# Two transformer layers on one core: stores of the query and key parts issued by ScalarE instead of SyncE

## The chip, the cores and the metric

The kernel runs on one core of one Trainium2 chip. A core has five engines that run their own instruction streams: TensorE (PE in the profile; PEld is its weight load), VectorE (DVE), ScalarE (ACT), GpSimd (POOL) and SyncE (SP), which issues DMAs and computes nothing. They meet at semaphores. SBUF is the memory that the engines work in, PSUM holds TensorE's results, and DRAM is outside; 16 DMA engines move data between DRAM and SBUF. The metric is the device time of one execution in microseconds (us).

## What is computed

The input is one sequence of 2048 tokens with 256 features, in float32. Two layers follow each other; each adds the normalised output of a causal attention with 16 heads of 16 features and then the normalised output of a gated feed-forward block (int8 weights, 1024 inner features):

```python
x = x + _layernorm(_L0_attn_ref(_layernorm(x), ...))   # q and kv through low-rank projections with a layernorm
x = x + _layernorm(_L0_ffn_ref(_layernorm(x), ...))
x = x + _layernorm(_L1_attn_ref(_layernorm(x), ...))   # q, k, v from one matrix w_qkv
x = x + _layernorm(_L1_ffn_ref(_layernorm(x), ...))
```

In both attentions the scores are `q @ k.T` times a scale, masked above the diagonal, through a softmax, times `v`, and then through an output matrix. The scores need nearly float32 accuracy.

## The kernel before

One program, written engine by engine, with explicit semaphores; both layers run through the same code (`L` is 0 or 1). In each layer there is a projection, the attention in 16 steps, the output projection, and the feed-forward block. The change lies in the projection.

**Units.** The queries and keys of a layer are made in 16 units. A unit is 128 features by 512 tokens (a chunk `c`; there are four). In layer 0 the order is, for each chunk, keys' rotary rows (`kr`), queries (`q`, first half), keys' other rows (`kn`), and at the end the second halves of the queries of the four chunks. In layer 1 it is first half of queries, first half of keys for each chunk, and then the second halves. From unit 12 on in layer 0, and from unit 8 on in layer 1, TensorE also makes the values, in pairs of token tiles (`v_products`; two pairs a unit in layer 0, one in layer 1), and VectorE moves them out of PSUM (`v_value`, line 688).

**Parts.** So that bf16 matmuls give scores of nearly float32 accuracy, each unit is split into three bf16 parts, which stand in one of PB = 5 buffers of `parts`. Four engines take a share in each unit `u`: TensorE makes the product in one of four PSUM banks; ScalarE writes the top part (`split_hi`, line 519) once the store of unit `u - 5`, which used the same buffer, has landed; VectorE subtracts it (`unit_rem`, line 681, after the low part of unit `u - 2` is done); ScalarE casts the remainder to the middle part (`split_mid`, line 524); GpSimd makes the low part (`split_lo`, line 423). ScalarE's order is top part of `u`, then middle part of `u - 1`. VectorE runs in order too: remainder of `u`, then the values that belong to `u`.

**Stores and stacks.** Each unit's parts are stored in DRAM (384 KB, `unit_dram`). When all units of a chunk that heads 0 to 3 need are stored, six loads bring the parts of these heads back, laid out as the stacks that the score matmuls use: three loads of queries (line 329), whose source is repeated `n` times over the partitions (`broadcast_to([n, ...])`), and three of keys (line 340), 768 KB together. `load_stacks(0, c)` does that for chunk `c`. SyncE issues both: after the store of unit `CHUNK_UNITS * (c + 1) + 1` it waits in `parts_complete` until the chunk's stores have landed, then issues the six loads, and then goes on to the next store. The stacks of heads 4 to 7 (`load_stacks(1, c)`) are loaded after the first transposed score matmuls of the layer (`t_filled`).

**After the units.** ScalarE converts the int8 weights of the feed-forward block to bf16 (`convert_ffn`, line 513), and then takes its share in the attention, whose first exponentials (line 569) come after the first step's scores. The attention's order is written out by hand in the string `TURNS`: scores for the maxima (S), their transposed form (T), products with the values (PV). TensorE begins the scores when all 16 remainders and all values are done.

SyncE's and ScalarE's DMAs go to queues of their own (q1 and q10 in the profile), GpSimd's to q0.

Of the kernel before, what the change touches and what calls it, by code (L numbers as in the profile page):

```python
# [45 lines left out]
NCH = T // CH  # L46
# [24 lines left out]
PB = 5  # L71
# [65 lines left out]
def build_program(nc, D, out):  # L137
# [11 lines left out]
    with ExitStack() as ctx:  # L149
        def sb(name, shape, dt):  # L150
            return ctx.enter_context(nc.sbuf_tensor(name, shape, dt))

        def sem(name):
            return ctx.enter_context(nc.semaphore(name))
# [18 lines left out]
        parts = sb("parts", [P, PB, 3, CH], BF16)  # L173
# [65 lines left out]
        def Sems(stage, *names):  # L239

            return namedtuple(stage, names)(*[sem(f"{stage}_{n}") for n in names])
# [5 lines left out]
        proj = [Sems("proj0", *SPLIT, "rot", "down_ps", "down_sb", "stat", "var", "std", "rstd", "z", "zt_ps", "zq_sb",  # L247
                     "zkv_sb"), Sems("proj1", *SPLIT)]
        parts_stored = [[sem(f"parts_stored{L}{b}") for b in range(PB)] for L in range(2)]
# [15 lines left out]
        NU = 16  # L265
        VU = NT // 2
        EARLY = (12, 8)
        CHUNK_UNITS = (3, 2)
# [9 lines left out]
        def unit_dram(L, u):  # L278

            kind, m, c = UNITS[L][u]  # L280
            if kind == "qk":
                kind, m = ("q", m) if m < 2 else ("k", m - 2)
            if kind in ("kn", "kr"):
                d = slice(0, DN) if kind == "kn" else slice(DN, DH)
                return D["k_parts0"][c, :, d, :, :].rearrange("s d h t -> (d h) s t")
            return D["q_parts" if kind == "q" else "k_parts1"][m, c, :, :, :, :].rearrange("s d h t -> (d h) s t")
# [14 lines left out]
        def before(L, plan, u):  # L301
            return plan.get(u, []) if L == 0 else []
# [11 lines left out]
        @block.sync  # L314
        def _(sp):
            xin = D["x"].rearrange("(i p) c -> p i c", p=P)
            for g in range(4):
                sp.dma_start(X[:, 4 * g:4 * g + 4, :], xin[:, 4 * g:4 * g + 4, :]).then_inc(x_in[g], 16)

            for L in range(2):  # L320

                def load_queries(g, c):

                    h0 = g % 2 * HG
                    for first, n in STACK_RUNS:
                        rows_ = slice(first * DH, (first + n) * DH)
                        part = Q_PARTS[first]
                        src = D["q_parts"][g // 2, c, part:part + 1, :, h0:h0 + HG, :]
                        sp.dma_start(q_stack[rows_, g % 2, c, :, :].rearrange("p h t -> p (h t)"),
                                     src.rearrange("s d h t -> s d (h t)").broadcast_to([n, DH, HG * CH])  # L330
                                     ).then_inc(stack_in[g % 2][c], 16)

                def load_keys(g, c):

                    h0 = g % 2 * HG
                    for first, n in STACK_RUNS:
                        rows_ = slice(first * DH, (first + n) * DH)
                        src = (D["k_parts0"][c, 0:n, :, g * HG:(g + 1) * HG, :] if L == 0 else
                               D["k_parts1"][g // 2, c, 0:n, :, h0:h0 + HG, :])
                        sp.dma_start(k_stack[rows_, g % 2, c, :, :].rearrange("p h t -> p (h t)"),  # L340
                                     src.rearrange("s d h t -> s d (h t)")).then_inc(stack_in[g % 2][c], 16)

                def load_stacks(g, c):
                    load_queries(g, c)
                    load_keys(g, c)

                def parts_complete(n):

                    for b in range(PB):
                        sp.wait_ge(parts_stored[L][b], 16 * ((n - b + PB - 1) // PB))  # L350

                for u in range(NU):
                    sp.wait_ge(proj[L].lo, u + 1)
                    sp.dma_start(unit_dram(L, u), parts[:, u % PB, :, :]).then_inc(parts_stored[L][u % PB], 16)
                    for c in range(NCH):
                        if u == CHUNK_UNITS[L] * (c + 1) + 1:
                            parts_complete(u - 1)
                            load_stacks(0, c)
                parts_complete(NU)
                if L == 0:  # L360
                    sp.wait_ge(proj[L].v_ps, VU)
                else:
                    sp.wait_ge(ffn[0].down, NCH * NI)
                sp.wait_ge(s.t_filled, L * T_N + 1)
                for c in range(NCH):
                    load_stacks(1, c)
                for n, (g, Q) in enumerate(STEPS):
                    if g + 2 < NG:
                        sp.wait_ge(s.t_filled, L * T_N + LAST_T[n] + 1)
                        for c in range(NCH):  # L370
                            if c == Q:
                                load_queries(g + 2, c)
                            if n == LAST_KEY_STEP[g, c]:
                                load_keys(g + 2, c)

            for g in range(4):
                sp.wait_ge(turn[4].added, 4 * g + 4)
                sp.dma_start(out.rearrange("(i p) c -> p i c", p=P)[:, 4 * g:4 * g + 4, :],
                             X[:, 4 * g:4 * g + 4, :]).then_inc(out_stored, 16)
            sp.wait_ge(out_stored, 64)  # L380
# [103 lines left out]
        def _(act):  # L484
# [22 lines left out]
            def convert_ffn(L):  # L507
                act.wait_ge(wraw_in[L], 48)
                if L == 1:
                    act.wait_ge(ffn[0].down, NCH * NI)  # L510
                n = KC * INTER
                for k in range(3):
                    nc.scalar.copy(w_ffn[:, k * n:(k + 1) * n], w_raw[:, k * n:(k + 1) * n]).then_inc(wffn_done[L], 1)

            def split_hi(L, u):
                act.wait_ge(proj[L].u_ps, u + 1)
                if u >= PB:
                    act.wait_ge(parts_stored[L][u % PB], 16 * (u // PB))
                nc.scalar.activation(parts[:, u % PB, 0, :], ps[:, u % 4, :], ACT.Identity,  # L519
                                     bias=unit_bias(L, u)).then_inc(proj[L].hi, 1)  # L520

            def split_mid(L, u):
                act.wait_ge(proj[L].rem, u + 1)
                nc.scalar.copy(parts[:, u % PB, 1, :], rem[:, u % 2, :]).then_inc(proj[L].mid, 1)  # L524

            act.dma_start(ident[:], D["ident"]).then_inc(ident_in, 16)
            act.dma_start(cols[:], D["cols"]).then_inc(consts_in, 16)
            act.dma_start(ident_bf[:], D["ident_bf"]).then_inc(consts_in, 16)
# [3 lines left out]
            for L in range(2):  # L532
# [10 lines left out]
                def chunk_scalar(what, c):  # L543

                    p = proj[0]
                    if what == "sqrt":
                        act.wait_ge(p.stat, 2 * TPC * (c + 1))
                        bs = slice(TPC * c, TPC * (c + 1))
                        nc.scalar.activation(std[:, bs, :], mv[:, bs, :, 1], ACT.Sqrt, bias=eps[:]).then_inc(p.std, 1)
                    else:  # L550
                        act.wait_ge(p.zt_ps, c + 1)
                        nc.scalar.activation(cq_t[0:DQ, c * CH:(c + 1) * CH], ps[0:DQ, 6, :], ACT.Identity,
                                             scale=col("q_g", n=DQ), bias=col("q_b", n=DQ)).then_inc(p.zq_sb, 1)

                for u in range(NU):
                    for what, c in before(L, ACT_BEFORE, u):
                        chunk_scalar(what, c)
                    split_hi(L, u)
                    if u > 0:
                        split_mid(L, u - 1)  # L560
                split_mid(L, NU - 1)
                convert_ffn(L)

                for o in ORDER:
# [33 lines left out]
                for u in range(NCH * NI):  # L598
                    c, i = divmod(u, NI)
# [576 lines left out]
```

## Time and profile before

| | us |
|---|---|
| median of 3 runs (lowest, highest) | 1277.28 (1277.22, 1281.62) |
| profiled execution, its own time | 1275.28 |
| its span, first to last instruction | 1273.5 |
| projection of layer 0, first top part to first score | 30.4 to 86.0 |
| projection of layer 1, first top part to first score | 659.2 to 708.1 |
| TensorE, VectorE, ScalarE, GpSimd busy | 1164.4, 1049.9, 720.6, 334.7 |

The profile is one execution, recorded by the chip; times in it count from the first instruction. An engine's row gives its busy time. A row of a timeline is a run of like instructions with its start and its length, the instruction's line, what it writes and reads, and in brackets how long the engine was idle ahead of it and what ended that. The chain of waits goes back from the last instruction to what released it, and so names what the time hung on. "DMA share" is the mean busy share of the 16 DMA engines.

### The profile page before, as it was taken

The numbers are of one execution on the slowest core, as the hardware profiler recorded it, in microseconds if no ns is written. First come the engines' busy times: TensorE is split into PE (matmuls) and PEld (weight loads), VectorE is DVE, ScalarE is ACT, GpSimd is POOL, SyncE is SP. The second block draws the span as 40 slices with busy tenths as digits, with TensorE's granted clock in tenths as the row PEclk, the third lists the DMA queues.
The fourth block names the chain that finished last, engine by engine and source line by source line (L and its number), as shares of the span: only waits on it lengthen the run. The fifth ranks groups of instructions, "written<-read, shape, count | busy, mean of one in ns | idle before, by whom it ended". The sixth has DMA issues, their size and how long they took to land.

```text
span 1273.5 us, 35512 instructions
## 1 busy us (share of the span) xinstructions
PE 1164.4 (91%) x14872; PEld 586.6 (46%) x14872; DVE 1049.9 (82%) x2746; ACT 720.6 (57%) x919; POOL 334.7 (26%) x561
## 2 busy tenths in 40 slices
PE   5769999999999998799978789999999999987996
PEld 4432344544444543566645224455444445454664
DVE  7759999999999862878863899999999988558776
ACT  2441377767677886234342407777767778843332
POOL 2321211122111133433442212111231112424433
PEclk9976699999999999899999659999999999997998
DMA  5354000211100000000026320021120000000000
GB/s 173 121 160 109 25 15 15 64 28 37 43 3 2 3 4 3 18 16 1 1 77 190 85 87 15 15 56 28 30 58 4 3 3 3 4 1 2 17 18 33
DMA packets 31600, 49.95 MB, mean 39 GB/s; under 512 B 7245, under 2 KB 24143, under 8 KB 31431
## 3 DMA queue, kind: packets, MB, share of 16 engines
q1 hardware_dynamic: 25376, 41.95, 11.9%
q0 software_dynamic: 5488, 5.34, 1.4%
q8 instruction: 117, 1.92, 0.6%
q10 hardware_dynamic: 576, 0.39, 0.1%
q14 instruction: 43, 0.35, 0.1%
HBM read 32.56 MB, written 14.68 MB: 37 GB/s over the span
## 4 chain that ended last, share of the span: by engine, by line
PE 68%; DVE 19%; DMA 4%; ACT 3%; POOL 3%; issue 2%; SPq 1%; ACTq 0%; POOLq 0%; DVEq 0%
PE ps L887 65%; DVE m_tile L780 6%; DVE ps L782 3%; DMA k_parts<-parts 2%; DVE region_p L640 1%; DVE stats L627 1%; ACT region_p L569 1%; DMA q_parts<-parts 1%; PE ps L1034 1%; POOL q_stack L455 1%; DVE region_p L838 1%; PE ps L882 1%; DVE rem L681 1%; POOL parts L423 1%; DVE region_p L754 1%
## 5 line engine op out<-in xcount | busy, mean ns | idle before, releaser
L569 ACT ACTIVATE region_p<-ps 128x1024 f32<-128x1024 f32 (+3 forms) x640 | 541.4, 894 | 246.9 <-PE ps L887 243.4
L780 DVE TENSOR_REDUCE m_tile<-ps 128x1 f32<-128x512 f32 x768 | 501.3, 685 | 28.0 <-PE ps L887 22.5
L887 PE MATMUL ps<-k_stack,q_stack 96*32 96x512 bf16 (+3 forms) x5120 | 435.2, 375 | 21.4 <-DVE v_all L688 7.6
L887 PE MATMUL ps<-q_stack,k_stack 99*32 99x512 bf16 (+3 forms) x5120 | 350.5, 352 | 3.6 <-ACT region_p L569 2.2
L887 PE MATMUL ps<-region_p,v_all 128*17 128x512 f32 (+3 forms) x2560 | 292.8, 531 | 5.0 <-POOL region_p L460 4.8
L782 DVE CUSTOM_DVE_ANT_0 ps<-ps,causal 128x128 f32<-128x128 f32 (+3 forms) x512 | 248.7, 497 | 27.8 <-PE ps L887 26.3
L887 PEld LDWEIGHTS ps<-k_stack,q_stack 96*32 96x32 bf16 x5120 | 144.0, 96 | 256.5 <-DVE m_tile L780 104.0
L887 PEld LDWEIGHTS ps<-q_stack,k_stack 99*32 99x32 bf16 x5120 | 140.3, 98 | 153.3 <-issue 56.7
L460 POOL TENSOR_SCALAR_AFFINE_SELECT region_p<-region_p 128x512 f32<-128x512 f32 x128 | 81.1, 635 | 275.3 <-ACT region_p L569 269.7
L887 PE MATMUL ps<-region_a,w_ffn 128*128 128x512 f16 x512 | 125.8, 392 | 6.1 <-DVE region_a L672 5.2
L603 ACT ACTIVATE k_stack<-ps,cols 128x512 f32<-128x512 f32 x64 | 44.0, 688 | 129.9 <-PE ps L887 125.2
L472 POOL TENSOR_TENSOR y_chunk<-k_stack 128x512 bf16<-128x512 f32 x64 | 66.9, 1046 | 121.6 <-DVE k_stack L850 121.6
L455 POOL DMA_DIRECT2D q_stack<-m_rows x128 | 70.0, 553 | 107.4 <-DVE m_rows L796 104.3
L887 PEld LDWEIGHTS ps<-region_p,v_all 128*17 128x17 f32 x2560 | 70.8, 98 | 49.9 <-POOL region_p L460 9.6
L887 PE MATMUL ps<-w_ffn,k_stack 128*128 128x256 bf16 x512 | 87.4, 273 | 2.8 <-POOL y_chunk L472 2.8
L847 DVE SCALAR_TENSOR_TENSOR k_stack<-ps,cols,k_stack 128x512 f32<-128x512 f32 x64 | 47.4, 741 | 41.8 <-ACT k_stack L603 39.5
L887 PEld LDWEIGHTS ps<-region_a,w_ffn 128*128 128x128 bf16 x512 | 51.2, 100 | 59.0 <-issue 13.1
L442 POOL CAST m_parts<-neg_max 128x16 bf16<-128x16 f32 x32 | 6.3, 196 | 262.0 <-DVE neg_max L789 262.0
L782 DVE DVE_READ_ACCUMULATOR2_ANT m_tile<- 128x1 f32 x512 | 72.1, 141 | 0.0
L887 PE MATMUL ps<-w_ffn,y_chunk 128*128 128x256 bf16 x256 | 69.8, 273 | 0.0
L681 DVE SCALAR_TENSOR_TENSOR rem<-ps,cols,parts 128x512 f32<-128x512 f32 x32 | 23.7, 747 | 50.7 <-ACT parts L519 40.7
L423 POOL TENSOR_TENSOR parts<-rem,parts 128x512 bf16<-128x512 f32 x32 | 36.4, 1154 | 97.4 <-ACT parts L524 97.4
(93 smaller groups left out, 895.6 us busy)
## 6 DMA issues: line engine op xcount, KB each, us to landing
k_parts<-parts SPq DMA_DIRECT2D x16, 384.0 KB, 7.9
q_parts<-parts SPq DMA_DIRECT2D x16, 384.0 KB, 8.7
q_stack<-q_parts SPq DMA_DIRECT2D x32, 192.0 KB
k_stack<-k_parts SPq DMA_DIRECT2D x32, 192.0 KB
q_stack<-q_parts SPq DMA_DIRECT2D x32, 128.0 KB
k_stack<-k_parts SPq DMA_DIRECT2D x32, 128.0 KB
X<-in_x SPq DMA_DIRECT2D x4, 512.0 KB, 6.6
q_stack<-q_parts SPq DMA_DIRECT2D x32, 64.0 KB
```

The costliest lines, as they stand in the source:

```text
L423: nc.gpsimd.tensor_tensor(parts[:, u % PB, 2, :], rem[:, u % 2, :], parts[:, u % PB, 1, :], ALU.subtract).then_inc(proj[L].lo, 1)
L455: pool.dma_start(dst, src).then_inc(mrows_in[o.n % 2], 16)
L460: nc.gpsimd.affine_select(out=blk, in_=blk, compare_op=ALU.is_ge, fill=0.0, base=0, pattern=[[0, HG], [1, P]], channel_multiplier=-1).then ...
L472: nc.gpsimd.tensor_tensor(flo_r[:, u % 3, :], frem_r[:, u % 3, :], frem_hi[:, u % 3, :], ALU.subtract).then_inc(ffn[L].lo, 1)
L569: nc.scalar.activation(probs[:, o.j % SLOTS, 2 * o.hp:2 * o.hp + 2, o.off:CH], psT[:, o.k % 2, :, o.off:CH], ACT.Exp, scale=SCALE).then_in ...
L603: nc.scalar.activation(gate_r[:, u % 2, :], ps[:, u % 2, :], ACT.Silu, scale=col("s_gate", layer=L, at=i)).then_inc(f.gate, 1)
L627: nc.vector.bn_stats(stats[:, i, which, :], tiles[:, i, :]).then_inc(after, 1)
L681: nc.vector.scalar_tensor_tensor(rem[:, u % 2, :], ps[:, u % 4, :], unit_bias(L, u), parts[:, u % PB, 0, :], ALU.add, ALU.subtract).then_i ...
L780: nc.vector.tensor_reduce(maximum, scores, AX.X, ALU.max).then_inc(s.ring_free, 1)
L782: nc.vector.tensor_tensor_reduce(scores, scores, causal[:, CH - n:CH], 1.0, MASKED, ALU.add, ALU.max, maximum).then_inc(s.ring_free, 1)
L847: nc.vector.scalar_tensor_tensor(fuse_r[:, u % 3, :], ps[:, 2 + u % 2, :], col("s_up", layer=L, at=i), gate_r[:, u % 2, :], ALU.mult, ALU. ...
L887: return pe.matmul(o, a, b, start=first, stop=last)
```

## The change

The stores leave SyncE's program and go to ScalarE's. SyncE then has, for each chunk, only the wait for the chunk's stores and the six loads. ScalarE gets `store_parts(L, u)`: it waits for the low part of unit `u` and issues the store; in the loop it stands behind the top part of `u + 2` and the middle part of `u + 1`, and the last two stores stand behind the last middle part, ahead of the conversion of the weights. What is stored and loaded, and which buffers are used, stays as it is.

```diff
@@ block.sync
-                for u in range(NU):
-                    sp.wait_ge(proj[L].lo, u + 1)
-                    sp.dma_start(unit_dram(L, u), parts[:, u % PB, :, :]).then_inc(parts_stored[L][u % PB], 16)
-                    for c in range(NCH):
-                        if u == CHUNK_UNITS[L] * (c + 1) + 1:
-                            parts_complete(u - 1)
-                            load_stacks(0, c)
+                for c in range(NCH):
+                    parts_complete(CHUNK_UNITS[L] * (c + 1))
+                    load_stacks(0, c)
                 parts_complete(NU)
@@ block.scalar
+            def store_parts(L, u):
+                act.wait_ge(proj[L].lo, u + 1)
+                act.dma_start(unit_dram(L, u), parts[:, u % PB, :, :]).then_inc(parts_stored[L][u % PB], 16)
...
                     split_hi(L, u)
                     if u > 0:
                         split_mid(L, u - 1)
+                    if u > 1:
+                        store_parts(L, u - 2)
                 split_mid(L, NU - 1)
+                store_parts(L, NU - 2)
+                store_parts(L, NU - 1)
                 convert_ffn(L)
```

## Rows read from the trace of the kernel before

**Rows 1.** Chain of waits, 24 to 125 us: start, length, what.

```profile
56.58 8.10 DMA k_parts<-parts
```

**Rows 2.** Chain of waits, 640 to 740 us: shares by line, and one piece.

```profile
by line: PE ps L887 17.9%; DMA q_parts<-parts 14.2%; DMA k_parts<-parts 12.9%; DVE ps L782 12.0%; DVE m_tile L780 9.9%; SPq L329 6.3%; SPq L340 3.7%; POOL parts L423 3.2%; ACT region_a L503 3.0%; issue 2.4%; DVE rem L681 2.3%; ACT parts L51
...
670.74 9.98 DMA k_parts<-parts
```

**Rows 3.** Timeline of ScalarE, layer 0: start, length, instruction, idle before.

```profile
64.76 0.69 ACT L519 ACTIVATE parts<-ps,cols 128x512 bf16<-128x512 f32 x1 [4.37 <-DMA k_parts<-parts]
...
75.85 0.69 ACT L519 ACTIVATE parts<-ps,cols 128x512 bf16<-128x512 f32 x1 [7.16 <-DMA k_parts<-parts]
...
102.46 1.02 ACT L569 ACTIVATE region_p<-ps 128x1024 f32<-128x1024 f32 x1 [10.65 <-PE ps L887]
```

**Rows 4.** ScalarE: waits of the whole span (total, times, longest); timeline of layer 1.

```profile
ACT parts L519 <- DMA q_parts<-parts: 28.6, 5, 8.9
...
ACT parts L519 <- DMA k_parts<-parts: 11.5, 2, 7.2
...
661.23 0.68 ACT L519 ACTIVATE parts<-ps,cols 128x512 bf16<-128x512 f32 x1
...
662.32 0.69 ACT L519 ACTIVATE parts<-ps,cols 128x512 bf16<-128x512 f32 x1
...
679.85 0.69 ACT L519 ACTIVATE parts<-ps,cols 128x512 bf16<-128x512 f32 x1 [8.93 <-DMA q_parts<-parts]
```

**Rows 5.** Timeline of TensorE, layer 0.

```profile
60.49 4.66 PE L887 MATMUL ps<-q_stack,w_attn 85*128 85x512 f32 x6 [2.51 <-issue]
...
66.79 1.02 PE L887 MATMUL ps<-q_stack,w_attn 85*128 85x512 f32 x2
...
78.04 3.78 PE L887 MATMUL ps<-w_attn,q_stack 128*128 128x256 f32 x8 [5.32 <-DVE v_all L688]
...
86.03 0.51 PE L887 MATMUL ps<-k_stack,q_stack 96*32 96x128 bf16 x12 [1.36 <-DVE v_all L688]
```

**Rows 6.** Timeline of SyncE: issues of one chunk's six loads.

```profile
115.02 6.07 SPq L329 DMA_DIRECT2D q_stack<-q_parts  x3
121.13 1.58 SPq L340 DMA_DIRECT2D k_stack<-k_parts  x3
```

**Rows 7.** Issues by tensor, whole span, ns min/median/max; landings of the key stores.

```profile
L329 SPq DMA_DIRECT2D q_stack<-q_parts x96: 404/632/4757, 53.1 to 947.9; - x96
...
DMA to landing us min/median/max: 2.5/7.9/12.3
```

**Rows 8.** Windows: us, busy time and count of five engines, PEclk, DMA share, GB/s.

```profile
64.00:65.60 1.60, 1.60 (x5) 0.94 (x4) 0.12 (x1) 0.84 (x2) 0.00 (x0) 0.64 0.13 47
...
690.00:693.60 3.60, 3.46 (x13) 2.06 (x12) 2.38 (x6) 1.13 (x3) 2.27 (x2) 1.00 0.17 64
```

**Rows 9.** The page's DMA queues; timeline of ScalarE's own issues.

```profile
q10 hardware_dynamic: 576, 0.39, 0.1%
...
1.26 0.45 ACTq L527 DMA_DIRECT2D cols<-in_cols  x1
```

**Rows 10.** Timeline of TensorE, layer 1.

```profile
674.65 1.88 PE L887 MATMUL ps<-region_a,w_attn 128*128 128x512 f32 x4
...
678.09 1.88 PE L887 MATMUL ps<-region_a,w_attn 128*128 128x512 f32 x4
682.04 2.90 PE L887 MATMUL ps<-w_attn,region_a 128*128 128x256 f32 x8 [2.06 <-DVE v_all L688]
...
708.12 1.48 PE L887 MATMUL ps<-k_stack,q_stack 96*32 96x128 bf16 x20 [6.25 <-DVE v_all L688]
```

**Rows 11.** Timeline of GpSimd, layer 1.

```profile
667.15 2.27 POOL L423 TENSOR_TENSOR parts<-rem,parts 128x512 bf16<-128x512 f32 x2 [0.73 <-ACT parts L524]
```

**Rows 12.** Windows: from the first score to the third step, both layers.

```profile
86.03:112.60 26.57, 23.28 (x301) 8.14 (x301) 25.16 (x84) 11.76 (x13) 6.15 (x13) 0.68 0.49 109
708.12:734.37 26.25, 23.45 (x301) 8.04 (x301) 25.04 (x83) 12.42 (x13) 6.76 (x14) 0.63 0.31 74
```

## The prediction

> **What bounds the kernel now.** I read the page first, then the chain of waits in the two projection stretches, then ScalarE's, TensorE's and SyncE's timelines there, then the DMA shares of short windows. The page shows TensorE busy for 91% of the span, an average that is of no use here, because the change touches only the two projections, about 50 us each. There the chain names something else. In layer 0 it crosses two landings of stores, the longer of 8.10 us from 56.58 on [rows 1]. In layer 1 it crosses two of 10 to 11 us, the first of 9.98, and 10.0% of the 100 us of that answer is SyncE issuing stack loads (6.3% at line 329 and 3.7% at line 340) while stores stand behind them [rows 2]. Who suffers is ScalarE at line 519, the split that writes the top part of unit u and needs the buffer of unit u-5: 4.37 us before unit 10 and 7.16 us before unit 13 in layer 0 [rows 3], 8.93 us before unit 9 of layer 1, and over seven units 28.6 + 11.5 = 40.1 us [rows 4]. VectorE stands in order behind those splits, so the values are evicted late, and TensorE idles for 5.32 us ahead of 78.04 and 6.25 ahead of 708.12 [rows 5, 10].
>
> Why a store takes so long: at its shortest it lands in 2.5 us, in the median in 7.9, at worst in 12.3 [rows 7]. Two things stand before it on SyncE. One is the program: the six loads of a chunk take 6.07 + 1.58 = 7.7 us to issue when loads pile up [rows 6], and one load issue up to 4.757 [rows 7]. The other is the queue. In the stretch in which unit 10 of layer 0 waits, the DMA share is 0.13, two engines of sixteen, and 0.17 where layer 1's query loads are issued [rows 8]. The loads of queries, it seems, occupy two or three engines for long (their source is repeated), and the shares of a store that belong to these engines queue behind them.
>
> **The change part by part.** 32 stores move from SyncE's queue to ScalarE's. ScalarE has a queue of its own: q10 holds the 0.39 MB of its four loads at the start, and none of the stores [rows 9]. Store u is now issued behind the top part of u+2 and the middle part of u+1. So it waits for no load any more, but for two further units.
>
> Layer 0. Store 5, on which unit 10 waits, goes out at about 56.6 as before (its turn, behind unit 7's split, comes no later). Unit 10's product is the first two of the six matmuls that begin at 60.49, so it is there at 61.4 [rows 5]: the store may take 4.8 us. Unit 13's product is finished at 67.8 (66.79 + 1.02), in the kernel before already, 8 us ahead of its split at 75.85 [rows 3, 5]. Its store, number 8, would follow unit 10's split and unit 9's cast (0.6 each), so at 62.6; it may take 5.2 us. If both are in time, TensorE runs through: after 67.8 there remain 24 value matmuls and 4 unit matmuls. A unit of 4 and a pair of values of 8 follow each other every 3.44 us in layer 1 (674.65 to 678.09) [rows 10]; both stream 2048 columns, so 1.72 each: 3 x 1.72 + 1.72 = 6.9, hence 74.7. The last eviction and the start of the scores cost 1.36, as before 86.03 [rows 5]. Scores would begin at 76.1 instead: 9.9 us. In that sum the eight matmuls at 78.04 shrink from 3.78 us to 1.7; they ran at the lower clock level, 1.2 GHz by their doubled time, behind the idleness that goes (the granted clock reads 0.64 in 64.0 to 65.6 and 1.00 in 690 to 693.6, where TensorE works on [rows 8]). How long a store in a queue of its own takes to land beside loads no row shows: not below 2.5, and 7.9 if the shared engines delay it as they do now, so 0 to 2.7 us late for unit 13. I take 1, nearer to the short end, as the 0.13 shows a store's shares waiting on two engines rather than the engines filled, and book 8.9.
>
> Layer 1. Here TensorE spaces the units, with 1.72 us each for a unit and a pair of values. At 679.97 (678.09 + 1.88) it stops for want of an evicted pair; five pairs and four units remain, 9 x 1.72 = 15.5, so they could end at 695.5, and scores begin some 1.2 later (an eviction and its hand-overs, nearest to the 1.36 of layer 0), 696.7 instead of 708.12: 11.4 us [rows 10]. Store 4, on which unit 9 waits, follows at 668.3, when its low part is done (667.15 + half of 2.27) [rows 11]. Unit 9's split came at 679.85 [rows 4] and TensorE went on 2.2 us later, at 682.04; it may thus come at 677.8, and 9 us are allowed, over the median landing. Later units have more: a unit and a pair are 3.44, and five buffers make 17. I book 11.0; 0.4 goes for the burst of stores 4 to 6, which come together.
>
> What ScalarE pays: 0.45 us for an issue, as its own at the start [rows 9]; the bounds are 0, if its sequencer issues while the engine works, and 4.76, SyncE's longest [rows 7]. Splits follow each other, with a cast between, every 1.09 us (661.23 to 662.32) [rows 4], so a unit costs ScalarE 1.54 us where TensorE needs 1.72 and later 3.44. That hides it; with ScalarE as the bound, 12 units would cost 12 x 0.45 = 5 us a layer. The added wait for the low part of u-2 keeps the next unit's split behind it, but the cast ahead of that split needs a remainder that had waited for a low part on VectorE already; I cost it at nothing; where that fails, it is at most one low part, 1.14 us (half of 2.27), an issue. Behind the last store stands the conversion of the FFN weights, later by GpSimd's low parts, 2.27 us for two [rows 11]; ScalarE idled 10.65 us ahead of its first exponential [rows 3], so nothing. SyncE's loads come no later, since they wait for landings alone. That scores don't wait for stacks: from their start to the third step 26.57 us pass in layer 0, where stacks still came (share 0.49), and 26.25 in layer 1 [rows 12]. So nothing there gives the gain back, and nothing adds to it.
>
> Sum: 8.9 + 11.0 = 19.9, 20 for short. The profiled execution took 1275.28 us with a span of 1273.5, so 1255 by it; the median, 1277.28, lies 2.0 higher, and by that 1257.3.
>
> The Trainium skill, in "DMA: Bandwidth & Descriptors" under "Issuing engines are not separate DMA queues", speaks against this change: whoever issues them, DMAs interleave on the same 16 engines, and a second issuer only saves the sequencer's time, usually small beside the transfer. The rows don't bear out "small": here the issue is up to 7.7 us beside a landing of 7.9. The same page, under "Queues, rings and completion order", says that each DMA engine takes turns, packet by packet, between the queue rows it has work for; by that a store would not wait out the loads ahead of it, and the sum above would hold.
>
> **The rivals.** First: the landing stays as long as now, since two engines carry both streams, and only the issue is saved. Layer 0 then: unit 10 at 64.5 (56.6 + 7.9), store 8 at 65.7, unit 13 at 73.6, 2 us; layer 1: 11 if landings stay under 9 us, and about 4 if they rise to the 12.3. Together 6 to 13, 1264 to 1271; the chain's own price of the load issues is 10.0 us [rows 2], so 1267. For it: the 12.3. Against it: the share of 0.13, which says that fourteen engines are free. It is what the first of the two rules gives.
>
> Second, slower: ScalarE's issue stands still while SyncE's is stuck, and with it the engine that makes the parts, inside the loop. With x us an issue a unit costs 1.09 + x. In layer 1 twelve units have 47 us as they are (661.23 to 708.12) [rows 4, 10], so x = 2.8 decides; layer 0 is taken alike. At 4.76 each, 12 x 5.85 = 70, 23 us more a layer, 46 in all: 1323. For it: loads will pile up more, now that SyncE does nothing else. Against it: of a chunk's six loads only one or two get stuck.
>
> Third: x near 2.8; the stall moves from the landing to the issue, and the time stays.
>
> **How the numbers follow.** Forecast (1251 to 1263) 0.70, first rival 0.17, third 0.05, second 0.08. Range 1251 to 1267: below, no store late (21.3 us) and some 5 us more if the first scores run at a fuller clock; above, the first rival's value. The measurement tells about 0.5% (6.4 us) from no change: faster needs under 1270.9, the forecast and nearly all of the first rival, 0.85; same 0.07; slower 0.08.
>
> **What would show it.** Right: q10 holds 12.6 MB more (32 x 384 KB); line 519's waits for landings fall from 40.1 us to under 5; scores begin near 76 in layer 0 and some 20 us earlier in layer 1; ScalarE's store issues take 0.45. The first rival shows landings near 8 us and waits left at units 10 and 13; the second, long issues on ScalarE and TensorE idle behind them. Later first exponentials, or scores that wait for stacks, would prove my zeros wrong.

## The result and the profile after

The changed kernel takes 1272.53 us in the median of 9 runs (1268.75 to 1275.05), the kernel before in as many runs of the same comparison 1277.82 (1275.72 to 1281.62). The ratio is 0.9954, with an interval of 0.994 to 0.9969. So it is faster, by 5.3 us, where 20 were forecast; 1272.5 lies outside the range of 1251 to 1267. The profiled execution took 1275.05 us with a span of 1273.3.

All stores did move. The page's DMA queues of the changed kernel (packets, MB, share of 16 engines' span) show 12.58 MB more on q10 than the 0.39 of [rows 9]:

```profile
q1 hardware_dynamic: 12576, 29.37, 9.0%
q10 hardware_dynamic: 13376, 12.97, 3.1%
```

They cost ScalarE nearly nothing to issue, but on the whole they land no sooner. These are the stores of queries and then the landings of the key stores in the view by tensor (issues, ns min/median/max), and two lines of the waits of ScalarE (total us, times, longest), all of the changed kernel, where line 515 is the top part's and 524 the store's:

```profile
L524 ACTq DMA_DIRECT2D q_parts<-parts x16: 366/366/424, 49.0 to 707.6; - x16
...
DMA to landing us min/median/max: 2.5/10.1/15.1
```

```profile
DMA to landing us min/median/max: 2.5/6.7/14.1
```

```profile
ACT parts L515 <- DMA q_parts<-parts: 19.1, 5, 7.2
...
ACT parts L515 <- DMA k_parts<-parts: 11.8, 3, 4.2
```

In the kernel before the landings of the query stores were these:

```profile
DMA to landing us min/median/max: 2.5/8.7/11.8
```

So a query store from a queue of its own takes 10.1 us in the median where it took 8.7, and 15.1 at worst where it took 11.8. A key store takes 6.7 in the median where [rows 7] has 7.9, and 14.1 at worst where they have 12.3. The waits of [rows 4], 40.1 us in seven, are still 30.9 in eight.

The chain of waits of the changed kernel shows the same in each layer (24 to 125 us, then 640 to 740 us):

```profile
55.93 10.68 DMA q_parts<-parts
...
70.76 8.56 DMA k_parts<-parts
...
81.59 4.55 PE ps L891 x10
```

```profile
676.05 15.07 DMA q_parts<-parts
...
693.66 11.40 DMA q_parts<-parts
```

In layer 0 the chain crosses two landings as it did before (8.10 us of [rows 1] and 7.73 then, 10.68 and 8.56 now). In layer 1 there are two landings again, longer than the 9.98 of [rows 2]; what has left that chain are SyncE's load issues, a tenth of its 100 us before. ScalarE's timeline in layer 1 after the change (start, length, instruction, idle before) shows stores and the splits that wait for them:

```profile
670.51 0.37 ACTq L524 DMA_DIRECT2D k_parts<-parts  x1
...
672.61 0.39 ACTq L524 DMA_DIRECT2D q_parts<-parts  x1
...
674.33 0.37 ACTq L524 DMA_DIRECT2D k_parts<-parts  x1
...
676.05 0.37 ACTq L524 DMA_DIRECT2D q_parts<-parts  x1
683.72 0.69 ACT L515 ACTIVATE parts<-ps,cols 128x512 bf16<-128x512 f32 x1 [7.22 <-DMA q_parts<-parts]
...
688.47 0.69 ACT L515 ACTIVATE parts<-ps,cols 128x512 bf16<-128x512 f32 x1 [3.56 <-DMA k_parts<-parts]
...
691.20 0.69 ACT L515 ACTIVATE parts<-ps,cols 128x512 bf16<-128x512 f32 x1 [1.53 <-DMA q_parts<-parts]
...
700.86 0.69 ACT L515 ACTIVATE parts<-ps,cols 128x512 bf16<-128x512 f32 x1 [4.19 <-DMA k_parts<-parts]
...
705.14 0.69 ACT L515 ACTIVATE parts<-ps,cols 128x512 bf16<-128x512 f32 x1 [3.09 <-DMA q_parts<-parts]
```

Unit 9 waits 7.22 us for store 4 (issued at 672.61), units 10 and 11 for stores 5 and 6, units 13, 14 and 15 for three more (the wait of unit 13, 1.98 us, is among the rows left out). The last of the sixteen splits comes 42.0 us after the first (663.12 to 705.14); in the first experiment below, where none waits for a landing, it is 36.3 (652.73 to 689.02).

The whole runs start a few us apart in different profiles: the first top part of layer 0 stands at 30.41 us before, at 33.76 after. So I compare stretches from now on, from a layer's first top part to its first score. In layer 0 the stretch went from 55.62 us (30.41 to 86.03) to 55.46 (33.76 to 89.22), in layer 1 from 48.93 (659.19 to 708.12) to 44.41 (663.12 to 707.53): 0.2 + 4.5 = 4.7 us, close to the 5.3 of the medians. The two profiled executions themselves are alike in length, 1273.5 and 1273.3 us: that of the changed kernel lost 3.4 us ahead of the first top part and 1.1 behind the projections, and no effect of the change was found there.

What two DMA engines do meanwhile can be read from the DMA view of a window. It is the changed kernel from 686.4 to 688.4 us, just before unit 10's split: packets, then each queue with its packets, MB and share of 16 engines:

```profile
DMA packets 49, 0.11 MB, mean 56 GB/s; under 512 B 3, under 2 KB 28, under 8 KB 49
...
q1 hardware_dynamic: 21, 0.09, 10.4%
q10 hardware_dynamic: 28, 0.03, 3.7%
```

Together 14.1% of 16 engines are 2.3 engines. The 21 packets of the loads take 10.4% of 16 x 2.0 us, so 3.33 us or 0.159 us each, with 4 KB in each; the 28 packets of the stores (three of them under 512 B, the rest 1 KB) 1.18 us, 0.042 each. The two queues get about the same number of packets through, one against the other, and so the loads have three quarters of the time of the engines that both need. The same view from 703.4 to 705.6, ahead of unit 15, has 24 packets and 36.

A store has 384 packets of 1 KB, so 24 for each of 16 engines: 24 x 0.042 = 1.0 us on an engine that it has for itself, and 24 x (0.042 + 0.159) = 4.8 us where each of them waits for a 4 KB packet. In layer 1 the stores before these waits were issued at 670.51, 672.61, 674.33 and 676.05, every 1.7 to 2.1 us. Four stores that need 4.8 us each on the same engines must pile up, and the last one lands 15 us after its issue. That was the theory for the experiments. No row names the engine of a packet, but the start times of the single packets behind the first view bear the turns out: from 686.93 to 687.61 us, two 1 KB packets (0.046 us each) and two 4 KB packets (0.159 each) start in turn, every 0.198 us, as two engines would do that each pass one of either kind.

### The profile page after: what moved, and what is told of

The parts are those of the page before. It is cut to its first block, busy times and chain, and to the rows that moved or that the text cites. A ratio compares the mean times of both kernels' runs of the same rounds, so it can differ in the third digit from the quotient of the medians.

```text
span 1273.3 us, 35512 instructions
## 1 busy us (share of the span) xinstructions
PE 1168.9 (92%) x14872; PEld 592.4 (47%) x14872; DVE 1050.0 (82%) x2746; ACT 721.9 (57%) x919; POOL 335.5 (26%) x561
## 3 DMA queue, kind: packets, MB, share of 16 engines
q1 hardware_dynamic: 12576, 29.37, 9.0%
q10 hardware_dynamic: 13376, 12.97, 3.1%
## 4 chain that ended last, share of the span: by engine, by line
PE 68%; DVE 18%; DMA 5%; ACT 3%; POOL 3%; issue 2%; ACTq 0%; POOLq 0%; DVEq 0%
PE ps L891 66%; DVE m_tile L784 6%; DVE ps L786 3%; DMA q_parts<-parts 3%; DVE region_p L644 1%; DVE stats L631 1%; ACT region_p L573 1%; POOL q_stack L451 1%; PE ps L1038 1%; DVE region_p L842 1%; PE ps L886 1%; DMA q_stack<-m_rows 1%; DMA k_parts<-parts 1%; DMA causal<-in_causal 1%; DVE region_p L758 1%
## 5 line engine op out<-in xcount | busy, mean ns | idle before, releaser
L891 PE MATMUL ps<-k_stack,q_stack 96*32 96x512 bf16 (+3 forms) x5120 | 436.4, 376 | 19.9 <-DVE m_tile L784 7.6
## 6 DMA issues: line engine op xcount, KB each, us to landing
q_parts<-parts ACTq DMA_DIRECT2D x16, 384.0 KB, 10.1
```

What stands on the lines that cost most here:

```text
L891: return pe.matmul(o, a, b, start=first, stop=last)
```

## The experiments

The theory (T): a repeated source holds a query load on two or three DMA engines, every store has pieces there, and those engines bound the projection whoever issues the store. The rivals: the order of the issues matters (what SyncE does between stores), the number of issues matters, or the buffers are just too few. In the table the waits are ScalarE's, for landings, in the whole span; the stretches are those defined above, layer 0 and layer 1. Each ratio is to runs of the kernel before in the same comparison, whose medians were 1277.8 (the change), 1276.2 (e1 to e4), 1277.3 (e5 to e7) and 1275.6 (e8, e9); medians of different comparisons differ by that much besides.

| kernel | median us | ratio to before | waits | stretches |
|---|---|---|---|---|
| before | 1277.82 | 1 | 40.1 | 55.62, 48.93 |
| after | 1272.53 | 0.9954 [0.994, 0.9969] | 30.9 | 55.46, 44.41 |
| e1 after, loads spread | 1258.61 | 0.9866 [0.9846, 0.9886] | 0 | 45.64, 39.03 |
| e2 before, loads spread | 1257.93 | 0.9859 [0.9841, 0.9877] | 2.1 | 45.96, 39.03 |
| e3 after, loads late | 1290.87 | 1.0116 [1.008, 1.0152] | 0 | 61.88, 55.25 |
| e4 after, 1 KB packets | 1264.28 | 0.9908 [0.9878, 0.9937] | 3.4 | 50.52, 39.04 |
| e5 after, 2 KB packets | 1258.32 | 0.9857 [0.984, 0.9873] | 18.1 | 49.31, 39.03 |
| e6 after, seven buffers | 1256.35 | 0.9837 [0.9816, 0.9858] | 0 | 45.61, 39.03 |
| e7 before, 1 KB packets | 1284.55 | 1.0058 [1.0038, 1.0078] | 44.5 | 56.75, 53.97 |
| e8 before, seven buffers | 1266.41 | 0.9923 [0.9906, 0.994] | 12.8 | 49.81, 40.81 |
| e9 after, spread and seven | 1256.23 | 0.9842 [0.9825, 0.9858] | 0 | 45.63, 39.03 |

**The changed kernel with spread query loads.** Each copy of a repeated source becomes a load of its own, 16 partitions from 16 rows: six query loads a chunk instead of three, the same bytes.

```diff
-        STACK_N = 16 * 2 * len(STACK_RUNS)
+        STACK_N = 16 * (len(Q_PARTS) + len(STACK_RUNS))
...
-                    for first, n in STACK_RUNS:
-                        rows_ = slice(first * DH, (first + n) * DH)
-                        part = Q_PARTS[first]
+                    for r, part in enumerate(Q_PARTS):
+                        rows_ = slice(r * DH, (r + 1) * DH)
...
-                                     src.rearrange("s d h t -> s d (h t)").broadcast_to([n, DH, HG * CH])
+                                     src.rearrange("s d h t -> s d (h t)")
```

> The changed kernel, with each query load of three or two copies split into single copies of 16 partitions (six query loads a chunk instead of three, the same bytes). Theory A: the query loads with a repeated source sit on two or three DMA engines, these alternate packet by packet between a 4 KB load and a 1 KB piece of a store, and so a store needs 24 x (0.046 + 0.159) = 4.9 us there; stores come every 1.7 to 3.4 us and pile up. Spread over 16 engines the loads leave them soon: ScalarE's waits for landings fall from 30.9 us (19.1 + 11.8) to under 6, the projections shorten from 55.5 and 44.4 us to about 47 and 36, the time is 1257 (1252 to 1262). Theory B, the stores are late because ScalarE issues them two units later, or because bytes of loads and stores together fill the engines: no change, 1270 to 1275.

It took 1258.61 us (1257.92 to 1259.74). No wait for a landing is left on ScalarE. The stores of queries in the view by tensor, and TensorE at the end of layer 0's projection:

```profile
L523 ACTq DMA_DIRECT2D q_parts<-parts x16: 366/367/408, 48.7 to 691.5; - x16
...
DMA to landing us min/median/max: 2.0/2.6/6.0
```

```profile
75.94 1.89 PE L890 MATMUL ps<-w_attn,q_stack 128*128 128x256 f32 x8
79.19 0.51 PE L890 MATMUL ps<-k_stack,q_stack 96*32 96x128 bf16 x12 [1.36 <-DVE v_all L691]
```

The landing falls from 10.1 us to 2.6, beside the same bytes of loads and more issues, and TensorE goes from the last pair of values to the scores with the 1.36 us that the forecast had. The cause is where the copies go, and that can be counted. The 32 stores are 12800 packets more on q10 (13376 against 576), so 400 each: 384 of 1 KB and 16 more, one for each engine. The spread loads move the same bytes with 2400 packets more on q1 than the 12576 above:

```profile
q1 hardware_dynamic: 14976, 29.38, 8.8%
```

The program has 32 sets of query loads, so that is 75 more in each. Six loads on 16 engines each end in 96 such packets; three loads on 3, 2 and 16 engines end in 21, and 96 - 21 = 75. By this count the loads of three and two copies did sit on three and two engines, and the third load, of one copy, on all 16.

**The kernel before with the same loads.** The same edit, stores on SyncE as before.

> The kernel before (stores on SyncE), with the same split of the query loads. Theory A: most of the 8 to 11 us of the landings was the queue of two engines, so they fall to 4 to 5 us; but the stores still stand behind nine load issues of some 0.42 us (3.8 us a chunk). Waits at the split fall from 40.1 to 10 or 15 us, the time is 1258 to 1268. Theory B (bytes fill the engines): 1275 to 1280, as before.

1257.93 us (1256.83 to 1259.65): the intervals of e1 and e2 lie on each other. The waits had been expected at 10 to 15 us, since SyncE issues nine loads a chunk between the stores there. That does not matter, as the one wait for a landing that ScalarE has left shows:

```profile
ACT parts L518 <- DMA k_parts<-parts: 2.1, 1, 2.1
```

With the loads spread, the change is worth nothing that can be measured.

**The loads after all stores.** The changed kernel, with the stacks of heads 0 to 3 loaded only when all sixteen stores of the layer have landed.

```diff
+                parts_complete(NU)
                 for c in range(NCH):
-                    parts_complete(CHUNK_UNITS[L] * (c + 1))
                     load_stacks(0, c)
-                parts_complete(NU)
```

> The changed kernel, with the stack loads of all four chunks of heads 0 to 3 issued only when all 16 stores have landed. Theory A: stores alone land in 2.5 to 3.5 us although ScalarE issues them at the same places, so the splits wait for no landing and all units are done 9 to 11 us earlier; the scores then wait for the first chunk's stack (3.3 us of issue and some 6 of transfer behind the last landing), so the time is near the changed kernel's, 1270 to 1278. Theory B (late issue by ScalarE): the waits of 30.9 us stay, and the time rises by 10 us a layer, to 1290.

1290.87 us (two runs, 1288.02 and 1293.72), slower. The stores land at once when no load runs beside them, but now the scores wait for the stacks (query stores by tensor; then TensorE at layer 0's first scores):

```profile
DMA to landing us min/median/max: 2.5/2.5/3.5
```

```profile
95.38 1.48 PE L890 MATMUL ps<-k_stack,q_stack 96*32 96x128 bf16 x20 [17.62 <-DMA k_stack<-k_parts]
```

The first half agrees with T: without loads beside them the landing is 2.5, and no wait is left, where theory B (ScalarE issues too late) had kept the 30.9 us. The time is B's 1290, but for another reason. The price was beyond the 1270 to 1278 that T expected: the scores wait 17.6 us for the loads in layer 0, and layer 1's stretch is 16.2 us longer than with spread loads (55.25 against 39.03). Early loads are worth more than what they cost the stores.

**Smaller packets.** If the engines take turns by packets, then a store's share of them rises when a load's packet is smaller. The changed kernel with one query load per head (1 KB packets, twelve query loads a chunk), and with one per two heads (2 KB, six of them):

```diff
-                        src = D["q_parts"][g // 2, c, part:part + 1, :, h0:h0 + HG, :]
-                        sp.dma_start(q_stack[rows_, g % 2, c, :, :].rearrange("p h t -> p (h t)"),
+                        for h in range(HG):
+                            src = D["q_parts"][g // 2, c, part:part + 1, :, h0 + h, :]
+                            sp.dma_start(q_stack[rows_, g % 2, c, h, :],
...
```

> The changed kernel, with each query load split by head, so that its packets have 1 KB instead of 4 KB, still on two or three DMA engines and with four times the issues. Theory A (engines alternate packet by packet): a store's share on these engines takes 24 x (0.046 + 0.046) = 2.2 us instead of 4.9, so ScalarE's waits fall from 30.9 us to under 12 and the time to 1262 to 1269, unless the 12 issues (5 us) a chunk make stacks late. Rival: engines share by bytes or in order of arrival; then the waits stay near 30 us or grow, 1272 or more.

> The changed kernel, with each query load split in two by heads: packets of 2 KB, six query issues a chunk as in the kernel with the spread loads, but still on two or three DMA engines. Theory (these engines take turns packet by packet between the loads' queue and the stores' queue): a store needs 24 x (0.046 + 0.08) = 3.0 us there, between 4.9 at 4 KB and 2.2 at 1 KB; median landings between those of the changed kernel (10.1 us for queries) and of the 1 KB packets (6.3), time 1264 to 1270. If instead the number of issues was what helped, the time is that of the spread loads, 1257 to 1260.

The query stores' landings, first with 1 KB and then with 2 KB packets:

```profile
DMA to landing us min/median/max: 2.5/6.3/8.2
```

```profile
DMA to landing us min/median/max: 2.5/8.6/11.3
```

With 10.1 at 4 KB the order is the one that turns by packets give. The times are not in that order: 1264.28 us (1262.56 to 1266.01) for 1 KB, as expected, and 1258.32 (1257.61 to 1260.03) for 2 KB. That is below T's 1264 to 1270 and in the range of the rival that the number of issues is what helped. Against that rival stands that e1 has as many issues as e5, yet landings of 2.6 us instead of 8.6 and no waits instead of 18.1 us. The stretches of 2 KB are 50.52 - 49.31 = 1.2 us shorter in layer 0 than those of 1 KB and equal in layer 1, so most of the 6 us lies outside the projections. Nor do the stretches of e5 fit its time: together they are 3.7 us longer than e1's (49.31 + 39.03 against 45.64 + 39.03), and the times are equal. The profiles show where that is made up: from layer 0's first score to layer 1's first top part 570.94 us pass in e5, 573.54 in e1 and 575.14 in e4, and e5's first top part stands at 31.38 us, e1's at 33.55. Why stays open, so the two times decide nothing between T and the rival; the landings and the waits do.

**Smaller packets without the change.** The kernel before with 1 KB packets tells whether the packets alone do it.

> The kernel before, with query loads in 1 KB packets (12 query issues a chunk), stores on SyncE. Theory: in one queue the packets' size gives the stores no turn; a chunk's loads hold the two engines as long as before and take 15 issues of 0.42 us, 6 us, ahead of the next store: waits at the split of 40 us or more, 1276 to 1290. If smaller packets help by themselves (less work for the engines), the time falls here too, to about 1265.

1284.55 us (two runs, 1284.44 and 1284.65), slower than before. Its ScalarE waits:

```profile
ACT parts L520 <- DMA q_parts<-parts: 31.3, 4, 8.5
...
ACT parts L520 <- DMA k_parts<-parts: 13.2, 2, 8.1
```

From its issue a query store there needs only 3.5 us in the median, yet the waits rise to 44.5 us, as fifteen load issues now stand ahead of a store in SyncE's program. Here it does matter that stores have a queue and an issuer of their own: the same loads give 1264.28 us with the change.

**Seven buffers of parts.** The changed kernel with `PB = 7` instead of 5, nothing else.

> The changed kernel with PB = 7 buffers of parts instead of 5; loads as in it. Theory (two engines hold up the landings, the splits stall only since a buffer is not free): landings stay long, 10 us in the median and 15 or more at worst, but the splits wait less, under 15 us instead of 30.9; the projections take about 49 and 40 us instead of 55.5 and 44.4, the time is 1260 to 1267. If something else spaces the units, no change: 1271 to 1275.

1256.35 us (two runs, 1254.75 and 1257.96). That is under the 1260 to 1267 that T expected. The landings are as long as ever, and nobody waits for them (query stores by tensor):

```profile
L524 ACTq DMA_DIRECT2D q_parts<-parts x16: 366/366/3579, 48.3 to 691.0; - x16
...
DMA to landing us min/median/max: 2.5/11.7/15.4
```

So T's "bound the projection" was too strong: the two engines make query stores late by up to 15.4 us, but they get through in time, and two more units of room hide it. One issue took 3.58 us, at the end of a projection, ahead of the conversion of the weights, which has room.

**Seven buffers without the change.**

> The kernel before (stores on SyncE) with seven buffers of parts instead of five. Theory A: the wait for a buffer is what costs, and two more units of room (some 7 us) cover landings of up to 12.3 us wherever the stores are issued; then ScalarE's waits for landings fall from 40.1 us to under 5 and the time is that of the changed kernel with seven buffers, 1255 to 1260 us. Theory B: on SyncE a store also stands behind the six load issues of a chunk (7.7 us), and with the units running through stores and loads collide more; then waits of 10 to 30 us stay and the time is 1262 to 1272 us, and the change is worth 6 to 14 us where buffers are plentiful.

1266.41 us (1264.22 to 1267.74), as theory B expected. Its chain of waits in layer 1 holds what the change takes away:

```profile
676.85 3.82 DMA k_parts<-parts
680.67 0.53 SPq L329
681.24 1.69 SPq L329
683.46 0.89 SPq L340
685.32 11.72 DMA q_parts<-parts
```

A landing, then the load issues, then the store that had stood behind them, with a landing of 11.72 us. Against e6 the change is worth 10.1 us by medians when there are seven buffers (11 by the ratios), twice its 5.3 with five. Against e9, which belongs to the same comparison as e8 but has spread loads too, it is 10.2.

**Both remedies.** The changed kernel with spread loads and seven buffers.

> The changed kernel with both remedies: every query load split into single copies of 16 partitions, and seven buffers. The theory that both remove the same wait (a store's pieces late on the two or three engines that carry the repeated query loads) expects no sum of the two: ScalarE has no wait for a landing in either already, the lengths from first top part to first score stay at 45.6 and 39.0 us, and the time is 1255 to 1260 us. The rival, that the two remove different losses, expects the gains to add in part: 1246 to 1253 us.

1256.23 us (1255.14 to 1256.85); the interval of its ratio overlaps with e6's and with e1's. The two remedies take away the same wait. This and e6 have the lowest medians, some 16 us under the changed kernel (14 by the ratios); e1, e2 and e5 lie less than 3 us above them.

## Why the prediction was wrong

**Where the time hangs: right.** The top part's waits for landings (line 519) set the length of both projections before. Without them (e1, e6, e9) the scores begin 45.6 and 39.0 us after the first top part; the forecast had 45.7 (76.1 - 30.4) and 37.5 (696.7 - 659.2). The 1.5 us of layer 1 come from the first twenty unit matmuls, which took 8.82 us in the profile of before and 10.53 in that of after, at another mean granted clock (windows before, then after: us, busy and count of five engines, PEclk, DMA share, GB/s):

```profile
660.82:669.64 8.82, 8.82 (x21) 4.04 (x22) 4.39 (x7) 7.25 (x13) 6.80 (x6) 1.00 0.56 185
```

```profile
664.75:675.28 10.53, 10.53 (x21) 4.64 (x22) 5.02 (x7) 7.49 (x13) 7.28 (x7) 0.84 0.50 164
```

They took 10.52 us in e1, e6 and e9 as well, so the profile of before is the exception, and the 4.5 us read for the change in layer 1 may be too small by up to 1.7; no run shows that.

The 19.9 us that the sum came to were there to be had: e6 lies 1277.3 - 1256.4 = 21 us under the kernel before in medians of the same comparison, with an interval of 18 to 24 us by its ratio, and its two stretches are 10.0 and 9.9 us shorter.

**The landing: the step that failed.** For layer 0 the prediction took stores to be "0 to 2.7 us late for unit 13, I take 1", since "the 0.13 shows a store's shares waiting on two engines rather than the engines filled". That is a store of 6.2 us (the 5.2 allowed and 1); it landed in 8.56. And store 4, which the sum did not have, took 10.68 and held unit 9's split for 5.29 us (line 515 at 66.70). The kernel before issued store 4 ahead of the first chunk's loads, and unit 9 did not wait for it. The changed kernel issues it behind them, since SyncE no longer has to issue stores 3 and 4 before it may load. These are the store and the loads, before and then after:

```profile
52.57 0.36 SPq L354 DMA_DIRECT2D q_parts<-parts  x1
53.12 2.00 SPq L329 DMA_DIRECT2D q_stack<-q_parts  x3
```

```profile
54.74 1.99 SPq L329 DMA_DIRECT2D q_stack<-q_parts  x3
...
55.93 0.37 ACTq L524 DMA_DIRECT2D q_parts<-parts  x1
```

From the first top part (30.41 and 33.76) the store goes out after 22.2 us in both, the loads after 22.7 before and 21.0 now. The prediction had only that the loads come no later; that they come earlier was a price of the change, and no run takes it by itself. The reading of 0.13 was the wrong way round. That fourteen engines are idle does not help a store, as it has landed only when its pieces on the other two have, and these two were full. I had bounded the landing by the rows of before, 2.5 and 7.9 us, which were themselves rows of stores that SyncE had held back. Issued as soon as they are ready, stores come closer together than 4.8 us, and the queue grows. That the engines take turns between the two queues is so, but it does not save the sum, as the prediction had it: a store does not wait out the loads, yet each of its 24 packets on such an engine waits for one of 4 KB.

For layer 1 it said that "9 us are allowed" for store 4 and that later units have more, 17 us by five buffers. Store 4 was issued at 672.61 and let unit 9 start at 683.72, after 11.1 us. And the 17 was mis-sized in itself: store u is issued behind the top part of u+2, so of five units' time only three are left, 3 x 3.44 = 10.3 us. The landings of 15.07 and 11.40 in the chain are over that. So the step that failed is the time of a landing, taken as 6.2 us in layer 0 and as at most 9 (17 for later units) in layer 1; it was 8.56 and 10.68 in layer 0, 11.1 for store 4 and up to 15.07 in layer 1. Of the 11.0 booked, 4.5 came, and of the 8.9 in layer 0, 0.2.

**ScalarE's issues: right.** They took 0.37 us (0.45 was taken), at most 0.42 within the loop; the second rival's long issues did not come with five buffers. The added wait for a low part cost 0.6 us once. The conversion started later, and ScalarE still idled ahead of its first exponential, 8.61 us where [rows 3] has 10.65:

```profile
105.56 1.02 ACT L573 ACTIVATE region_p<-ps 128x1024 f32<-128x1024 f32 x1 [8.61 <-PE ps L891]
```

**The first rival: right in its mechanism**, and it should have been the forecast. Two engines carry both streams, and only the issue is saved. It had 2 us in layer 0 and, if landings rise to 12.3, about 4 in layer 1, so 1271 at its high end; 0.2 and 4.5 were measured, and a time 1.5 us over that end. What I held against it, that fourteen engines are free, was the mistake named above.

The Trainium skill's "Issuing engines are not separate DMA queues" (in "DMA: Bandwidth & Descriptors") names this outcome: DMAs interleave on the same 16 engines, and another issuer saves only its sequencer's time. The time came out much as that rule has it: SyncE's load issues have left the chain of layer 1, and 5.3 us were gained. With seven buffers the change is worth 10.1 us (e8 against e6), so here what it saves is not small.

The same page, under "Rules for kernel authors", says that an access pattern whose outermost dimension is a repeat of c copies confines the whole DMA to c engines at most. The DMA shares of 0.13 and 0.17 in [rows 8] agree (2.1 and 2.7 engines of 16, with copies of 2 and 3), and so does the count of packets in e1. e1 and e2 show its price here by their ratios: 11 us beside the change ((0.9954 - 0.9866) x 1277.8; 14 by the medians), 18 without it (0.0141 x 1277.8).

## What to carry to other kernels

Here a store landed only when its pieces on the two or three crowded engines were done, 10.1 us against 2.6 with those engines clear, so a low DMA share beside a long landing is a warning and no comfort: look, in the window of the wait, at the packets and the share of each queue, and ask which transfer sits on those few engines. Before a store is moved to another issuer, take the time between stores and the time that one needs on its most crowded engine; if the second is longer, the stores pile up whoever issues them, and spreading the other transfer or giving more buffers is the remedy. When counting how long a buffer may take, begin at the place in the program where its store is issued, not where the buffer is filled.

## What was not expected of the hardware

Two hardware queues that meet on the same DMA engines pass about one packet against one, 21 of 4 KB to 28 of at most 1 KB in 2.0 us, so the queue with the smaller packets gets a quarter of the engines' time (3.7% against 10.4%); landings of 10.1, 8.6 and 6.3 us beside packets of 4, 2 and 1 KB agree.

An issue of ScalarE takes 0.37 us, and up to 3.58 at the end of a projection in e6, where landings are longest; that several stores of the queue were still under way is the likely reason, and not shown. SyncE's took up to 4.76 in [rows 7]. What stands behind such an issue in the program, here the conversion of the weights, comes that much later.

The first top part of layer 0 begins between 30.4 and 33.8 us in the profiles of these kernels, whose programs are alike up to there; why stays open.
